# One operation on the whole scan state in place of two on its halves

## The chip, the core and the metric

The kernel runs on one core of a Trainium2 chip. The metric is the time of one execution on the device in microseconds (us). The engines are named as the profile names them: PE (matmuls), PEld (the loading of their weights), DVE (the vector engine), ACT (the scalar engine), POOL (GpSimd) and SP (which issues most of the DMAs). Each runs its own instruction stream in order, and they are held together by semaphores alone.

## The reference

A block with two parts: a selective state-space scan with conditioning by a modulation vector, and then a mixture of eight experts with two taken for each token. The part that matters here is the scan over 256 time steps, for 32 sequences, 128 channels `d` and 32 states `n` each:

```
def step(state, inp):
    x_t, dt_t, B_t, C_t = inp
    A_bar = jnp.exp(dt_t[:, :, None] * A[None])
    B_bar = dt_t[:, :, None] * B_t[:, None, :]
    state = jnp.clip(state * A_bar + B_bar * x_t[:, :, None], -10.0, 10.0)
    y = jnp.einsum('bn,bdn->bd', C_t, state)
    return (state, y)
```

Because of the clip, a step needs the whole result of the step before it, so the 256 steps run one after the other. Around the scan stand layer norms, the projections `xz`, `dt`, `B`, `C` and `out`, a convolution of four taps, the routing, and the feed-forward layers of the experts.

## The kernel before, in words

The 256 time steps are cut into 16 rounds (`c`) of 16 steps (`k`). In each round six stages work on six different chunks of 16 x 32 tokens at once: `norm` two rounds ahead of the scan, `prep` one ahead, `scan`, `post` one behind, `ffn` two and `moe` three behind. The first two rounds of the scan therefore run without `ffn` and `moe`, the first of them without `post` too, and the last ones without `norm` or `prep`. Everything beside the scan is laid between the scan's operations by hand: the table `WORK` (L70) and the lists in the bodies of the engines say what goes in which of the 16 steps.

The state of the scan is 128 partitions (4 sequences x 32 states) by 1024 columns (8 groups of sequences x 128 channels). In PSUM it is the tile `scan_ps`, four banks of which 256 columns each are used; in SBUF it is `state`, which has two buffers. A step is a chain of four operations on it, called T, D, A and C below, and a fifth, R, that reads it:

- **T**, `turn_decays` (PE, L1423): eight transposes put the decays of the step into `scan_ps`, one for each group.
- **D**, `decay_state` (DVE, L1039): `scan_ps` times the state of the step before, back into `scan_ps`.
- **A**, `add_inputs` (PE, L1443): eight matmuls of 32 rows add the inputs. Each is two instructions in the trace.
- **C**, `clip_state` (DVE, L1048): clips `scan_ps` into `state`.
- **R**, `read_out` (PE, L1462): eight matmuls form `y` of the step before.

With `HALVES = 2` each of T, D, A and C is done in two pieces of four groups (two banks, 512 columns) and with one semaphore count for each piece: T of a half waits for C of that half in the step before, D of a half for T of that half, and so on. Groups 0 to 3 are the first half, 4 to 7 the second.

The streams of the two engines that carry the scan are, in step `k`:

- PE: A(k), R(k-1), the work at place "a" of the step, T(k+1), the products of the experts' first layer (`UPS`, L59) and the work at place "b", then A(k+1). What stands between T(k+1) and A(k+1) is called the **b work** below, what stands between R and T the **a work**.
- DVE: D(k), the other vector work of the step (the **middle work**), C(k), and in steps 0 to 3 and 10 some vector work behind C.

The middle work by step: index of the two largest logits (1), marking (2), ranks (3), experts (4), `dt` (5, 6), `b_tok` and the moments of `x` (7), the moments of `o` and the gated shared output (8), normalisations (9, 10, 13), moments (12), the shares of the two experts and the first weighing (14), the second weighing and a copy (15).

The lines that the change reaches through the constant are the loops over halves:

```
for i in range(HALVES):                                             # L1035, D
    dve.wait_ge(decay_turned, HALVES * n + i + 1)
    ...
for i in range(HALVES):                                             # L1418, T
    ...
        pe.wait_ge(state_done, HALVES * (n - 1) + i + 1)
    for g in range(i * HG, (i + 1) * HG):
...
    for g in [*range(i * HG, (i + 1) * HG, 2), *range(i * HG + 1, (i + 1) * HG, 2)]:   # L1440, A
```

Other waits on `added`, `decay_turned` and `state_done` are multiples of `HALVES` and mean whole steps (SP L471, POOL L532, ACT L767 and L804, PE L1451, L1609, L1625).

Of the kernel before, what the change touches and what calls it, by code (L numbers as in the profile page):

```python
# [41 lines left out]
FT = F // P  # L42
EX = E + 1
ROWS = 32
HALVES = 2
HG = BG // HALVES
HBUF = 2
BATCHES, PER = 4, 4
# [91 lines left out]
def adaln_block(nc, x, in_w, in_b, conv_w, conv_b, a_log, b_w, b_b, c_w, c_b, dt_w, dt_b, out_w, out_b,  # L140
                ln_g, ln_beta, wg, w_ffn, c_t, wmod, out, slots_in, slots_out):
    ctx = ExitStack()
    with ctx:
# [239 lines left out]
        def _(sp):  # L383
# [58 lines left out]
            def body(c):  # L442
# [27 lines left out]
                if c == CH - 1:  # L470
                    sp.wait_ge(decay_turned, HALVES * (T * c + SPT))  # L471
                    for e in range(E):
# [26 lines left out]
        def _(pool):  # L499
# [28 lines left out]
            def b_half(half, q):  # L528

                pool.wait_ge(b_kept, q + 1)  # L530
                if not isinstance(q, int) or q >= 1:
                    pool.wait_ge(added, HALVES * (T * (q - 1) + HT * (half + 1)))  # L532
                for j in (2 * half, 2 * half + 1):
# [207 lines left out]
        def _(act):  # L741
# [20 lines left out]
            def decays(half, q, n0, n1):  # L762

                if n0 == 0:
                    act.wait_ge(dt_done, q + 1)
                    if not isinstance(q, int) or q >= 1:
                        act.wait_ge(decay_turned, HALVES * (T * (q - 1) + HT * (half + 1)))  # L767
                for n in range(n0, n1):
# [32 lines left out]
            def dtx_half(half, q):  # L801

                if not isinstance(q, int) or q >= 1:
                    act.wait_ge(added, HALVES * (T * (q - 1) + HT * (half + 1)))  # L804
                nc.scalar.activation(dtx_tok[:, 2 * half:2 * half + 2, :],
# [128 lines left out]
        def _(dve):  # L934
# [97 lines left out]
            def decay_state(k, c):  # L1032

                n = T * c + k
                for i in range(HALVES):  # L1035
                    dve.wait_ge(decay_turned, HALVES * n + i + 1)
# [671 lines left out]
```

## Time and profile before

| | |
|---|---|
| median of 3 runs | 1254.14 us (1253.75 to 1254.43) |
| the profiled execution | 1254.28 us, its span 1252.5 us |
| mean granted clock of TensorE | 0.971 |
| PE busy | 1145.4 us, 91% of the span |
| DVE busy | 1017.5 us, 81% |
| ACT busy | 819.2 us, 65% |
| POOL busy | 786.7 us, 63% |

Busy time is the time in which an engine has an instruction under way; matmuls overlap in their pipeline, so that a busy PE need not be at its peak. Some 60 us lie ahead of the scan's first step, and some 75 us behind its last one. The granted clock of TensorE has two levels in this trace, 1.0 (2.4 GHz) and 0.5 (1.2 GHz).

### The profile page before, as it was taken

To read this page: it belongs to the slowest core of one execution; us is meant where nothing else is said; L and a number is where in the kernel's file an instruction comes from. 1 tells how busy PE (TensorE), PEld (TensorE's weight loads), DVE (VectorE), ACT (ScalarE), POOL (GpSimd) and SP (SyncE) were. 2 spreads that over 40 slices of the span, in tenths; PEclk is the share of its full clock that TensorE was granted. 3 is DMA by queue.
4 is the path that set the end of the run, shared out by engine and by line. 5 is a ranking of instruction groups with operands and counts; after the bars stand their busy time and mean duration, and the time that the engine had idled before them with its cause. 6 is when DMAs were issued, how large, how long until landed. Compare 5 with 4: busy or idle time off the path is not lost.

```text
span 1252.5 us, 36511 instructions
## 1 busy us (share of the span) xinstructions
PE 1145.4 (91%) x13874; PEld 909.4 (73%) x13874; DVE 1017.5 (81%) x2537; ACT 819.2 (65%) x1654; POOL 786.7 (63%) x715
## 2 busy tenths in 40 slices
PE   2398888999999999999999999999999999999998
PEld 1266666878778786878778787877878687877876
DVE  4277889797988889898988989798898989787753
ACT  1674837776677768677676777667776867764432
POOL 3633366576686767767676767677676766646350
PEclk7599999999999999999999999999999999999999
DMA  4000003425143433524244342524444341524600
GB/s 127 18 2 11 2 19 105 117 79 157 51 149 111 129 116 106 154 56 156 79 136 120 119 128 77 162 56 137 115 134 119 102 147 39 175 69 136 192 20 18
DMA packets 135198, 123.48 MB, mean 99 GB/s; under 512 B 13936, under 2 KB 101488, under 8 KB 135024
## 3 DMA queue, kind: packets, MB, share of 16 engines
q1 hardware_dynamic: 126560, 105.78, 28.4%
q0 software_dynamic: 7168, 14.69, 4.0%
q8 instruction: 110, 1.80, 0.6%
q10 hardware_dynamic: 1296, 0.68, 0.2%
q14 instruction: 64, 0.52, 0.1%
HBM read 92.79 MB, written 28.31 MB: 97 GB/s over the span
## 4 chain that ended last, share of the span: by engine, by line
PE 76%; DVE 14%; issue 5%; ACT 3%; POOL 1%; DVEq 1%; SPq 0%; DMA 0%; POOLq 0%; ACTq 0%
PE scan_ps L1423 20%; PE scan_ps L1443 13%; PE work L1530 10%; PE y_ps L1462 8%; PE up_ps L1573 6%; PE work L1469 5%; DVE state L1048 4%; PE scan_ps L1632 3%; DVE scan_ps L1039 2%; ACT decay L771 2%; PE up_ps L1569 2%; DVE rt L1226 1%; PE work L1491 1%; PE scan_ps L1617 1%; PE up_ps L1617 1%
## 5 line engine op out<-in xcount | busy, mean ns | idle before, releaser
L771 ACT ACTIVATE decay<-dt,neg_a 128x256 f32<-128x256 f32 x1024 | 425.1, 497 | 1.1 <-DVE dt L1078 0.5
L1048 DVE TENSOR_SCALAR state<-scan_ps 128x512 f32<-128x512 f32 x512 | 328.8, 684 | 77.6 <-PE scan_ps L1443 75.3
L1039 DVE TENSOR_TENSOR scan_ps<-scan_ps,state 128x512 f32<-128x512 f32 x512 | 332.5, 694 | 62.9 <-PE scan_ps L1423 59.1
L1423 PE MATMUL scan_ps<-ident,decay 128*128 128x128 f32 x2048 | 300.1, 284 | 49.1 <-DVE state L1048 44.1
L1423 PEld LDWEIGHTS scan_ps<-ident,decay 128*128 128x128 f32 x2048 | 227.8, 143 | 103.8 <-DVE state L1048 66.3
L1443 PE MATMUL scan_ps<-dtx_tok,b_rows 32*128 32x128 f32 x4096 | 217.9, 297 | 9.1 <-DVE scan_ps L1039 9.1
L1443 PEld LDWEIGHTS scan_ps<-dtx_tok,b_rows 32*128 32x128 f32 x4096 | 166.4, 186 | 82.3 <-DVE scan_ps L1039 59.8
L1462 PE MATMUL y_ps<-state,c_diag 128*32 128x128 f32 x4096 | 164.9, 279 | 0.0
L592 POOL DMA_INDIRECT slots_in<-h,place x112 | 111.5, 996 | 69.5 <-issue 44.3
L534 POOL TENSOR_TENSOR b_rows<-b_tok,row_mask 128x1024 f32<-128x1024 f32 x64 | 120.9, 1912 | 17.8 <-PE scan_ps L1443 17.8
L544 POOL DMA_INDIRECT yg<-slots_out,place x112 | 108.3, 967 | 37.2 <-issue 30.9
L1462 PEld LDWEIGHTS y_ps<-state,c_diag 128*32 128x32 f32 x4096 | 96.2, 109 | 30.9 <-issue 0.2
L782 ACT ACTIVATE hid<-up_ps 128x512 f32<-128x512 f32 x140 | 80.7, 596 | 55.6 <-PE up_ps L1573 35.1
L1573 PE MATMUL up_ps<-xg_t,w_batch 128*128 128x128 f32 x896 | 111.5, 278 | 1.9 <-DMA w_batch<-in_w_ffn 0.9
L790 ACT ACTIVATE xg_t<-work 128x512 f32<-128x512 f32 x56 | 33.5, 598 | 121.7 <-PE work L1469 92.1
L1530 PE MATMUL work<-w_batch,hid 128*128 128x128 f32 x896 | 110.5, 276 | 0.0
L1573 PEld LDWEIGHTS up_ps<-xg_t,w_batch 128*128 128x128 f32 x896 | 104.3, 192 | 5.8 <-issue 5.1
L1530 PEld LDWEIGHTS work<-w_batch,hid 128*128 128x128 f32 x896 | 104.4, 192 | 0.9 <-issue 0.2
L757 ACT ACT_TABLE_LOAD x52 | 66.7, 1283 | 0.9
L575 POOL TENSOR_TENSOR cv<-cv,scratch 128x512 f32<-128x512 f32 x48 | 61.1, 1273 | 3.8
L523 POOL TENSOR_TENSOR ve<-mv,eps_t 128x4 f32<-128x4 f32 (+1 forms) x48 | 9.8, 203 | 77.6 <-DVE mv L967 68.5
L782 ACT ACT_TABLE_LOAD x42 | 53.9, 1283 | 0.7
(188 smaller groups left out, 1539.8 us busy)
## 6 DMA issues: line engine op xcount, KB each, us to landing
w_batch<-in_w_ffn SPq DMA_DIRECT2D x224, 256.0 KB
xg<-slots_in SPq DMA_DIRECT2D x56, 256.0 KB, 3.4
slots_out<-yo SPq DMA_DIRECT2D x56, 256.0 KB, 3.2
x_in<-in_x SPq DMA_DIRECT2D x64, 64.0 KB, 2.4
x_res<-in_x SPq DMA_DIRECT2D x64, 64.0 KB, 3.5
out_y<-base SPq DMA_DIRECT2D x64, 64.0 KB, 1.8
slots_in<-xg SPq DMA_DIRECT2D x4, 512.0 KB, 6.1
decay<-in_w_ffn SPq DMA_DIRECT2D x8, 256.0 KB, 4.3
```

Source lines behind the costliest of these rows:

```text
L534: last = nc.gpsimd.tensor_tensor(b_rows[:, j, :, :, :], b_tok[:, j, :].unsqueeze(1).unsqueeze(3).broadcast_to([P, ROWS // BQ, N, BQ]), row ...
L544: nc.gpsimd.indirect_dma_start(yg[:, i, j, :], None, slots_out[q % 2][:, :], bass.IndirectOffsetOnAxis(ap=place[:, q % 2, i * NT + j:i * N ...
L592: nc.gpsimd.indirect_dma_start(slots_in[q % 2][:, :], bass.IndirectOffsetOnAxis(ap=place[:, q % 2, i * NT + j:i * NT + j + 1], axis=0), h2 ...
L771: nc.scalar.activation(decay[:, groups, n, :], dt[:, q % 2, tokens].rearrange("p (g b) -> p g b", b=BQ), ACT.Exp, scale=neg_a[:, n:n + 1]) ...
L782: nc.scalar.activation(hid[:, n % HBUF, f, :], up_ps[f][:, :], ACT.Gelu).then_inc(gelu_done[f], 1)
L1039: nc.vector.tensor_tensor(half_of(i), half_of(i), rows_of_state(k + 1, i), ALU.mult).then_inc(decayed, 1)
L1048: nc.vector.tensor_scalar(rows_of_state(k, i), half_of(i), -CLIP, CLIP, ALU.max, ALU.min).then_inc(state_done, 1)
L1423: last = nc.tensor.matmul(scan_ps[:, g // 2, g % 2 * D:(g % 2 + 1) * D], decay[:, at // BQ, :, :].rearrange("p n b -> p (n b)"), ident[:, ...
L1443: last = nc.tensor.matmul(scan_ps[:, g // 2, g % 2 * D:(g % 2 + 1) * D], b_rows[strip, j, at // BQ, :, :].rearrange("p n b -> p (n b)"), d ...
L1462: last = nc.tensor.matmul(y_ps[rows(tile), k // SPT, :], blocks[:, at:at + NB], state[:, k % 2, g * D:(g + 1) * D], start=(place == 0), st ...
L1530: last = nc.tensor.matmul(work[:, u * D:(u + 1) * D], hid[:, n % HBUF, f, u * P:(u + 1) * P], w[:, F + f * D:F + (f + 1) * D], start=(f == ...
L1573: last = nc.tensor.matmul(up_ps[f][:, u * P:(u + 1) * P], w_batch[:, m % 2, u, f * P:(f + 1) * P], xg_t[:, u * P:(u + 1) * P], start=True, ...
```

## The change

One constant is changed, from two halves to one. Each of the loops above then runs once, over eight groups and 1024 columns, and each semaphore counts one for each step.

```
-HALVES = 2
+HALVES = 1
 HG = BG // HALVES
```

On DVE, the vector work of steps 6 to 8 in a full round stood like this (D is L1039, C is L1048; between them `b_tok` and the moments of `x`, the middle work of step 7):

```order
L1048 TENSOR_SCALAR state<-scan_ps 128x512 [waits y_done,added]
L1048 TENSOR_SCALAR state<-scan_ps 128x512 [waits added]
L1039 TENSOR_TENSOR scan_ps<-scan_ps,state 128x2x256 [waits state_done,decay_turned] x2
L1094 TENSOR_TENSOR b_tok<-work,b_b_row 128x128 [waits rows_done1,work_full]
L964 BN_STATS bn1<-x_in 128x6 [waits b_kept,x_loaded]
L964 BN_STATS bn1<-x_in 128x6 x4
L967 BN_AGGR mv1<-bn1 128x2 x5
L1048 TENSOR_SCALAR state<-scan_ps 128x512 [waits y_done,added]
L1048 TENSOR_SCALAR state<-scan_ps 128x512 [waits added]
```

and stands now like this:

```order
L1048 TENSOR_SCALAR state<-scan_ps 128x1024 [waits y_done,added]
L1039 TENSOR_TENSOR scan_ps<-scan_ps,state 128x4x256 [waits state_done,decay_turned]
L1094 TENSOR_TENSOR b_tok<-work,b_b_row 128x128 [waits rows_done1,work_full]
L964 BN_STATS bn1<-x_in 128x6 [waits b_kept,x_loaded]
L964 BN_STATS bn1<-x_in 128x6 x4
L967 BN_AGGR mv1<-bn1 128x2 x5
L1048 TENSOR_SCALAR state<-scan_ps 128x1024 [waits y_done,added]
```

Nothing is moved past anything else; two operations with a wait each have become one of double width with one wait.

On PE, the stretch from T to A around the products of the experts' first layer in step 13 stood like this (T is L1423, the products are L1573, A is L1443; `decayed` is what D counts, `state_done` what C counts):

```order
L1423 MATMUL scan_ps<-ident,decay 128x128 [waits state_done]
L1423 MATMUL scan_ps<-ident,decay 128x128 x3
L1423 MATMUL scan_ps<-ident,decay 128x128 [waits state_done]
L1423 MATMUL scan_ps<-ident,decay 128x128 x3
L1573 MATMUL up_ps0<-xg_t,w_batch 128x128 [waits gelu_done0,w_loaded1,work_read]
L1573 MATMUL up_ps0<-xg_t,w_batch 128x128 x3
L1573 MATMUL up_ps1<-xg_t,w_batch 128x128 [waits gelu_done1]
L1573 MATMUL up_ps1<-xg_t,w_batch 128x128 x3
L1443 MATMUL scan_ps<-dtx_tok,b_rows 128x128 [waits decayed]
L1443 MATMUL scan_ps<-dtx_tok,b_rows 128x128 x3
L1443 MATMUL scan_ps<-dtx_tok,b_rows 128x128 [waits decayed]
L1443 MATMUL scan_ps<-dtx_tok,b_rows 128x128 x3
```

and stands now like this:

```order
L1423 MATMUL scan_ps<-ident,decay 128x128 [waits state_done]
L1423 MATMUL scan_ps<-ident,decay 128x128 x7
L1573 MATMUL up_ps0<-xg_t,w_batch 128x128 [waits gelu_done0,w_loaded1,work_read]
L1573 MATMUL up_ps0<-xg_t,w_batch 128x128 x3
L1573 MATMUL up_ps1<-xg_t,w_batch 128x128 [waits gelu_done1]
L1573 MATMUL up_ps1<-xg_t,w_batch 128x128 x3
L1443 MATMUL scan_ps<-dtx_tok,b_rows 128x128 [waits decayed]
L1443 MATMUL scan_ps<-dtx_tok,b_rows 128x128 x7
```

The number of matmuls is the same; two waits of eight are gone from each step's T and A, and those that are left wait for the whole state. Within A the groups are now taken in the order 0, 2, 4, 6, 1, 3, 5, 7 where it was 0, 2, 1, 3, 4, 6, 5, 7: the strips of 32 rows that follow one another are four different ones, not two. ACT, POOL and SP have the same instructions in the same order.

## Rows read from the trace of the kernel before

**Rows 1.** The page: busy time by engine, and the chain that ended last by engine.

```profile
PE 1145.4 (91%) x13874; PEld 909.4 (73%) x13874; DVE 1017.5 (81%) x2537; ACT 819.2 (65%) x1654; POOL 786.7 (63%) x715
...
PE 76%; DVE 14%; issue 5%; ACT 3%; POOL 1%; DVEq 1%; SPq 0%; DMA 0%; POOLq 0%; ACTq 0%
```

**Rows 2.** The page's groups of C and D: busy, mean ns | idle before, releaser.

```profile
L1048 DVE TENSOR_SCALAR state<-scan_ps 128x512 f32<-128x512 f32 x512 | 328.8, 684 | 77.6 <-PE scan_ps L1443 75.3
L1039 DVE TENSOR_TENSOR scan_ps<-scan_ps,state 128x512 f32<-128x512 f32 x512 | 332.5, 694 | 62.9 <-PE scan_ps L1423 59.1
```

**Rows 3.** Windows, rounds 0, 1, 7, 8: length, busy PE, PEld, DVE, ACT, POOL, granted clock, DMA.

```profile
60.00:119.40 59.40, 53.96 (x657) 40.81 (x656) 46.42 (x85) 35.92 (x80) 20.60 (x18) 0.93 0.02 6
119.40:180.60 61.20, 53.24 (x688) 39.61 (x686) 51.55 (x114) 37.20 (x83) 32.41 (x29) 1.00 0.04 11
...
538.50:609.70 71.20, 67.94 (x869) 54.73 (x867) 62.75 (x152) 50.90 (x104) 51.30 (x47) 1.00 0.39 116
609.70:682.20 72.50, 69.25 (x868) 56.24 (x867) 62.96 (x151) 50.78 (x104) 51.19 (x47) 0.98 0.38 114
```

**Rows 4.** Timeline of PE, steps 9 and 10: start, length, operation; T, b work, A, R.

```profile
652.54 1.04 PE L1423 MATMUL scan_ps<-ident,decay 128*128 128x128 f32 x8
653.41 2.03 PE L1573 MATMUL up_ps<-xg_t,w_batch 128*128 128x128 f32 x16
655.37 0.74 PE L1443 MATMUL scan_ps<-dtx_tok,b_rows 32*128 32x128 f32 x16
656.04 0.64 PE L1462 MATMUL y_ps<-state,c_diag 128*32 128x128 f32 x16
```

**Rows 5.** Timeline of DVE: D of step 5, C of step 5, D of step 6.

```profile
630.38 1.30 DVE L1039 TENSOR_TENSOR scan_ps<-scan_ps,state 128x512 f32<-128x512 f32 x2
...
632.50 1.28 DVE L1048 TENSOR_SCALAR state<-scan_ps 128x512 f32<-128x512 f32 x2
633.94 1.30 DVE L1039 TENSOR_TENSOR scan_ps<-scan_ps,state 128x512 f32<-128x512 f32 x2 [0.15 <-PE scan_ps L1423]
```

**Rows 6.** Timeline of PE: A in step 1, T in steps 6, 7 and 14.

```profile
614.51 1.31 PE L1443 MATMUL scan_ps<-dtx_tok,b_rows 32*128 32x128 f32 x16
...
636.84 1.25 PE L1423 MATMUL scan_ps<-ident,decay 128*128 128x128 f32 x8 [0.19 <-DVE state L1048]
...
641.68 1.94 PE L1423 MATMUL scan_ps<-ident,decay 128*128 128x128 f32 x8 [1.51 <-DVE state L1048]
...
676.93 1.25 PE L1423 MATMUL scan_ps<-ident,decay 128*128 128x128 f32 x8 [1.25 <-DVE state L1048]
```

**Rows 7.** Timeline of DVE: middle work of steps 3, 7, 9, 14, 15, and some C.

```profile
623.53 0.48 DVE L1246 TENSOR_TENSOR over<-counts,limits 128x288 bf16<-128x288 f32 x1
...
625.38 1.29 DVE L1048 TENSOR_SCALAR state<-scan_ps 128x512 f32<-128x512 f32 x2
...
638.94 0.29 DVE L1094 TENSOR_TENSOR b_tok<-work,b_b_row 128x128 f32<-128x128 f32 x1
...
640.88 1.25 DVE L1048 TENSOR_SCALAR state<-scan_ps 128x512 f32<-128x512 f32 x2
...
649.73 1.36 DVE L972 TENSOR_SCALAR h<-x_in,mv,rstd 128x128 f32<-128x128 f32 x5
...
672.41 1.39 DVE L1226 TENSOR_SCALAR rt<-rt 128x4 f32<-128x4 f32 x1
...
676.19 1.27 DVE L1048 TENSOR_SCALAR state<-scan_ps 128x512 f32<-128x512 f32 x2
...
678.82 1.13 DVE L1290 SCALAR_TENSOR_TENSOR yg<-yg,shares 128x128 f32<-128x128 f32 x4
```

**Rows 8.** Timeline of POOL, step 14: two operations on `b_rows`.

```profile
671.86 3.78 POOL L534 TENSOR_TENSOR b_rows<-b_tok,row_mask 128x1024 f32<-128x1024 f32 x2
```

**Rows 9.** Groups of DVE by form: a product from PSUM of 128 columns.

```profile
L1170 DVE TENSOR_TENSOR yz<-work,z_act 128x128 f32<-128x128 f32 x60 | 13.3, 283 | 0.5 <-PE work L1469 0.5
```

**Rows 10.** Windows, behind step 7's stand in round 8, columns as in rows 3.

```profile
641.70:645.10 3.40, 3.40 (x17) 3.40 (x18) 2.57 (x7) 0.16 (x1) 2.37 (x3) 0.51 0.92 345
```

## The prediction, made before the changed kernel was run

> **What bounds the kernel now.** I read the page's busy times and its chain first. PE is busy for 91% of the span and carries 76% of the chain that ended last, DVE 14% [rows 1]: for most of the time the kernel runs at the pace of PE's stream, and DVE's work on the state lies beside it. Next the two groups that the change doubles in width. Before its 1024 operations C and D, DVE stood 77.6 and 62.9 us in all, nearly always for PE's A or T [rows 2]; 140 us over some 1117 us of scan is little, so each side mostly finds its operand ready. Then windows by round, which give the figure that the sum is made against: a full round takes 71.2 us at full clock and 72.5 us where the clock fell once; round 0 takes 59.4 and round 1 61.2 us [rows 3]. Five of the sixteen rounds read 0.98 like the last of these. A full round is 4.45 us for each step.
>
> Last the timeline, for how a step is made. PE goes T, b work, A, R, a work, without a gap in a step with experts' products [rows 4]: 652.54, 653.41, 655.37, 656.04. That works because of the halves: while DVE is on the second half of D or C, PE is on the first half's A or T, and the other way round. Where C of step 5 ends, D of step 6 starts 0.16 us later (632.50 + 1.28 to 633.94), though eight transposes lie between [rows 5]: four of them ran under the second half of C, and four under the first half of D.
>
> **What the change removes.** Two halves back to back take 1.28 to 1.30 us [rows 5]. One operation of 1024 columns is not in the trace. A product from PSUM takes 283 ns for 128 columns and 694 for 512 [rows 2, 9], which is 1.07 ns a column. From below, 1024 columns without any start-up are 1.10 us; from above, twice 0.694 is 1.39 us. The slope gives 0.694 + 512 x 1.07 ns = 1.24 us. I take 1.23 for D and, as C's half is 10 ns shorter, 1.22 for C, since the slope comes from the same kind of operation. That saves 0.07 us twice a step, 36 us of DVE in 256 steps, if DVE were what a step waits for.
>
> The Trainium skill says both things of such a change (Perfetto Trace Analysis, Optimizing Scalar/DVE Operations): larger operations raise throughput where the engine is saturated, and where it is not, but causes gaps on others, breaking instructions up lets work complete sooner. By its 125 ns for an access to PSUM the first half would give, as an estimate, 256 x 2 x 0.125 = 64 us off, 1190 us. Rows 2 say which half holds here: DVE waits for PE before both operations, so it isn't saturated.
>
> **What it adds: four waits in a row.** With one piece, T waits for all of C, D for all of T, A for all of D, and C for all of A. Nothing of the chain runs beside the chain any more. Its links:
>
> - D 1.23 and C 1.22.
> - A 0.74, as the sixteen instructions take when both halves are ready [rows 4]. Where the halves came one behind the other it is 1.31 [rows 6], and the second half of D trails the first by 1.30 - 0.69 = 0.61 [rows 2, 5], so one half alone takes 0.70. Four strips in turn in place of two can thus win little: 0.70 to 0.74.
> - T 1.09. It lasts 1.04 when it runs on from other work, and its transposes are issued in 653.41 - 652.54 = 0.87 [rows 4], 0.11 each. After a stand its first half takes 0.65: 1.25 [rows 6] less the 0.60 by which C's second half trails (1.28 - 0.68). Four more are 0.44.
> - Four hand-overs, 0.19 together: in rows 5, C's end (633.78) to D's start is 0.16, with the rest of a T between, and T of step 6 starts at 636.84 after a stand of 0.19 for a C that was under way. No row isolates one; 0.05 each is an estimate from there, with 0.02 and 0.10 as its ends.
>
> A step is then at least 1.23 + 0.74 + 1.22 + 1.09 + 0.19 = **4.47 us**, against some 3.4 to 3.6 for the light steps now (633.94 - 630.38 is 3.56 [rows 5]). In such a step all else is hidden: R starts 0.67 after A (656.04 - 655.37 [rows 4]), lasts 0.64 and lies under C with the a work, and the b work lies under D.
>
> Three things make a step longer than that.
>
> First, b work that outlasts D. T's last transpose ends 0.28 after its issue (1.04 - 0.87 + 0.11), D ends 0.05 + 1.23 later, and A may start after another 0.05, 1.61 in all. The b work starts 0.11 after that last issue, so what is over 1.50 us shows. Products of experts take 1.96 (655.37 - 653.41 [rows 4]), those of the second layer 1.88 by the same reading. Steps 10 to 13 grow by 0.46, 0.38, 0.46 and 0.38: 1.68.
>
> Second, middle work that outlasts A. DVE starts it 0.08 before D's end (0.69 against 0.61), and C could start 0.05 + 0.74 + 0.05 behind that end: what is over 0.92 us pushes C. It is 1.85 in step 3 (623.53 to 625.38), 1.94 in step 7 (638.94 to 640.88), 1.36 in step 9, 3.78 in step 14 (672.41 to 676.19) and 1.83 in step 15 (678.82 to the next C) [rows 7]; steps 2 and 8 read in the same way have 1.47 and 1.90. In step 14 an operation on four columns takes 1.39 us, and a second one like it is as slow: they end together with POOL's two operations on `b_rows`, 671.86 to 675.64 [rows 7, 8]. POOL's pair follows step 13's normalisation, so it slides with the longer step by less than DVE's does; I take 0.44 off, 3.34. The seven excesses are 0.55, 0.93, 1.02, 0.98, 0.44, 2.42 and 0.91: 7.25.
>
> Third, work behind C. At most it is step 2's, four products of rows 9 one after the other and a copy, some 1.1 us; T and its two hand-overs take 1.19, so it costs nothing.
>
> A full round: 16 x 4.47 + 1.68 + 7.25 = 80.45 us against 71.2, so +9.2. Fourteen rounds: +129. Round 0 has only step 7's and 9's excess, 71.5 + 1.5 = 73.0, +13.6; round 1 has a little vector work of `post` more (steps 8, 10, 12, 13), 74.0, +12.8. Together **+155 us**. The 60 us before the scan and the 75 behind it have none of the four operations.
>
> **The clock.** In steps 7 and 14 PE stands 1.51 and 1.25 us before T [rows 6]. The stand of step 7 is there in all full rounds, and in five of them the clock fell to 0.5 behind it: 0.51 over the next 3.4 us [rows 10]. A round with a fall costs 72.5 - 71.2 = 1.3 us. Now step 7 has two stands, 0.6 before A and 1.7 before T, and step 14 one of 2.2. I take a fall in each round at step 7, in half of them at step 14, and a few in the light rounds 0 and 1: 25, twenty more than now, at 1.25: +25 us. From below: none more, 0. From above: three in each full round and one in two steps of rounds 0 and 1, 58, which is 53 more, +66.
>
> The sum is made against the profiled execution: 1254.3 + 155 + 25 = 1434 us; the median of the runs, 1254.1, is the same within 0.2.
>
> **The rivals.**
>
> *The clock falls often.* Every step now has two stands of PE. The Trainium skill warns of just that (TensorE: Matmul & The Clock Gate, A second HAM failure mode): short idle times between groups of matmuls make the clock swing between its two levels. Against it: the stand of 1.25 us in step 14 brought no fall [rows 6]. With 58 falls it is 1254 + 155 + 66 = 1475 us.
>
> *Step 14 comes apart from POOL.* If DVE's two small operations no longer meet `b_rows`, they take some 0.2 us each, the excess falls from 2.42 to about 0.4 and fourteen rounds give back 28: 1406 us. For it: the places of both move. Against: POOL's pair is tied to step 13's normalisation and lasts 3.78.
>
> *Only the light steps pay.* If A with four strips at once, and T, were much shorter than read, the steps with experts' products would stay at PE's pace, 4.5 to 4.65, and the middle work would find room: the round is then 71.2 plus 1.0 for each of some five light steps, +5: 1254 + 14 x 5 + 26 = 1350 us. Against: a half's A alone is no shorter than 0.70.
>
> *DVE is what a step waits for.* Then A and T are covered by DVE's other work, and only the saved 36 us show: 1218 us, faster. It decides where middle work is over 0.92 us and the work behind C over 1.2 in the same step; seven steps have the first, none the second. And rows 2 show DVE standing, not working, in 140 us.
>
> *A no-change* would need the halves to be no use now; rows 5 show them at work in every step.
>
> **How the numbers follow.** Forecast 0.72, with 1400 to 1462 as its own range (clock falls from 5 to 40, hand-overs at either end). Frequent falls 0.11, step 14 apart from POOL 0.09, only light steps 0.05, DVE the bound 0.02, no change 0.01. The range takes in the second and third cases: 1388 to 1480. D and C at their upper end, 1.39 and 1.37, would add up to 0.31 a step, 80 us; that is outside, as the slope from 128 to 512 columns speaks against it. A change under 0.2% can't be told from none here; faster is 0.02, same 0.01, slower 0.97.
>
> **What would show it.** In the profile after: D and C 256 times each at 1.22 to 1.24 us; DVE's stand before C and D several times 140 us, released by PE; T waiting for C in almost all steps, where now it does in few; light steps (4, 5) at 4.4 to 4.5 us; step 14 near 6.9; PE's share of the chain lower and DVE's far higher, towards a half; full rounds near 80 to 82 us; more than five windows at half clock. It is wrong if D or C is over 1.3 us, if A takes over 0.8, if the light steps stay under 4.2, or if full rounds come under 77.

## The result, and the profile after

The changed kernel takes 1480.7 us (median of 4 runs, 1480.36 to 1482.42) against 1254.29 us before: a ratio of 1.1799, 95% interval 1.1783 to 1.1815. It is 226 us slower; the forecast was 180 us slower. The median lies outside the 1400 to 1462 given for the forecast itself and 0.7 us above the upper end, 1480, of the range that takes in two rivals. The profiled execution took 1482.4 us, its span 1480.7.

The page, busy time and the chain that ended last, answers to [rows 1]:

```profile
PE 1192.7 (81%) x13874; PEld 939.6 (63%) x13874; DVE 991.3 (67%) x2025; ACT 823.7 (56%) x1654; POOL 784.2 (53%) x715
...
PE 49%; DVE 39%; issue 8%; ACT 2%; POOL 1%; DVEq 1%; SPq 0%; DMA 0%; POOLq 0%; ACTq 0%
```

PE executes the same 13874 matmuls and is 47 us longer at it, DVE is 26 us shorter. DVE's share of the chain went from 14% to 39%: two engines now take turns on one path. The page's groups of D, T, C and A (busy, mean ns | idle before, releaser) answer to [rows 2]:

```profile
L1039 DVE TENSOR_TENSOR scan_ps<-scan_ps,state 128x1024 f32<-128x1024 f32 x256 | 315.4, 1232 | 311.9 <-PE scan_ps L1423 311.9
L1423 PE MATMUL scan_ps<-ident,decay 128*128 128x128 f32 x2048 | 315.3, 303 | 161.8 <-DVE state L1048 156.4
L1048 DVE TENSOR_SCALAR state<-scan_ps 128x1024 f32<-128x1024 f32 x256 | 312.4, 1220 | 81.5 <-PE scan_ps L1443 78.6
L1443 PE MATMUL scan_ps<-dtx_tok,b_rows 32*128 32x128 f32 x4096 | 196.6, 308 | 77.5 <-DVE scan_ps L1039 68.8
```

Each of the four stands for the one before it in the chain: D for T, T for C, C for A, A for D. DVE stands 393 us before C and D where it stood 140. Windows of rounds 0, 1, 7 and 9, columns as in [rows 3]:

```profile
61.20:147.10 85.90, 60.21 (x653) 43.88 (x653) 44.37 (x53) 36.32 (x80) 21.65 (x18) 0.70 0.02 4
147.10:230.30 83.20, 58.86 (x688) 43.44 (x689) 49.75 (x83) 37.29 (x82) 31.14 (x28) 0.77 0.03 8
...
648.20:730.00 81.80, 68.82 (x870) 55.11 (x868) 60.39 (x119) 51.16 (x103) 50.91 (x47) 0.98 0.33 101
...
815.30:901.40 86.10, 72.99 (x867) 58.78 (x868) 61.62 (x119) 51.18 (x103) 51.33 (x47) 0.92 0.33 96
```

Two things are in these rows. A full round takes 81.8 or 86.1 us instead of 71.2, and the granted clock is lower: 0.92 in round 9, 0.70 and 0.77 in the light rounds 0 and 1. The trace has 31 falls of the clock to half in the scan, some 205 us of half clock together; before, there were five of 3.4 us. Both kernels also begin the scan at half clock, for its first 8 to 10 us, which is not counted as a fall.

A light step of round 9, first DVE (D, C, the next D), then PE (A, R, T); start, length, operation, idle time before:

```profile
835.65 1.23 DVE L1039 TENSOR_TENSOR scan_ps<-scan_ps,state 128x1024 f32<-128x1024 f32 x1 [0.79 <-PE scan_ps L1423]
837.73 1.23 DVE L1048 TENSOR_SCALAR state<-scan_ps 128x1024 f32<-128x1024 f32 x1
840.14 1.23 DVE L1039 TENSOR_TENSOR scan_ps<-scan_ps,state 128x1024 f32<-128x1024 f32 x1 [1.19 <-PE scan_ps L1423]
```

```profile
836.93 0.73 PE L1443 MATMUL scan_ps<-dtx_tok,b_rows 32*128 32x128 f32 x16 [0.46 <-DVE scan_ps L1039]
837.59 0.65 PE L1462 MATMUL y_ps<-state,c_diag 128*32 128x128 f32 x16
839.01 1.09 PE L1423 MATMUL scan_ps<-ident,decay 128*128 128x128 f32 x8 [0.77 <-DVE state L1048]
```

Put together, the step reads D 835.65 to 836.88, A 836.93 to 837.66, C 837.73 to 838.96, T 839.01 to 840.10, the next D at 840.14: 4.49 us, with hand-overs of 0.04 to 0.07; none of T, D, A and C runs beside another. In [rows 5] the time from one D to the next was 3.56.

Step 7 of round 9 and what follows it, in windows (columns as above):

```profile
852.60:855.90 3.30, 2.37 (x11) 2.40 (x12) 1.18 (x2) 0.00 (x0) 2.76 (x4) 0.51 0.43 143
855.90:859.40 3.50, 3.50 (x22) 3.27 (x25) 2.47 (x10) 0.00 (x0) 1.21 (x2) 0.50 0.00 0
...
862.90:868.80 5.90, 4.15 (x58) 3.47 (x57) 4.71 (x8) 3.29 (x5) 2.37 (x3) 1.00 0.34 100
```

and D of steps 7 to 10 on DVE's timeline, with T of step 7, the products behind it and A of step 8 on PE's:

```profile
849.13 1.23 DVE L1039 TENSOR_TENSOR scan_ps<-scan_ps,state 128x1024 f32<-128x1024 f32 x1 [1.19 <-PE scan_ps L1423]
855.51 1.23 DVE L1039 TENSOR_TENSOR scan_ps<-scan_ps,state 128x1024 f32<-128x1024 f32 x1 [2.12 <-PE scan_ps L1423]
862.32 1.23 DVE L1039 TENSOR_TENSOR scan_ps<-scan_ps,state 128x1024 f32<-128x1024 f32 x1 [1.19 <-PE scan_ps L1423]
868.77 1.23 DVE L1039 TENSOR_TENSOR scan_ps<-scan_ps,state 128x1024 f32<-128x1024 f32 x1 [1.19 <-PE scan_ps L1423]
```

```profile
853.53 1.94 PE L1423 MATMUL scan_ps<-ident,decay 128*128 128x128 f32 x8 [1.81 <-DVE state L1048]
855.26 3.62 PE L1530 MATMUL work<-w_shared,hid 128*128 128x128 f32 x16
858.81 1.02 PE L1443 MATMUL scan_ps<-dtx_tok,b_rows 32*128 32x128 f32 x16
```

PE stands 1.81 us before T, the clock goes to half for 6.8 us (852.6 to 859.4), T of step 7 takes 1.94 instead of 1.09 and A of step 8 1.02 instead of 0.73. From D to D the three steps take 6.38, 6.81 and 6.45; in the same round of e6 below, without this fall, they take 5.51, 5.66 and 4.88, and the sixteen products take 1.95 instead of 3.62. One such fall costs 3.6 us here.

The last 1.6 of these 3.6 us are lost in step 9, when the clock is back at 1.00 (862.90 to 868.80). DVE comes to its five normalisations of that step later than without the fall, and now an operation of POOL on `base` runs beside them. The changed kernel, then e6, where it comes behind them:

```profile
863.47 2.99 DVE L972 TENSOR_SCALAR h<-x_in,mv,rstd 128x128 f32<-128x128 f32 x5
864.29 1.30 POOL L623 TENSOR_TENSOR base<-base,x 128x512 f32<-128x512 f32 x1
```

```profile
843.45 1.36 DVE L983 TENSOR_SCALAR h<-x_in,mv,rstd 128x128 f32<-128x128 f32 x5
845.46 1.28 POOL L634 TENSOR_TENSOR base<-base,x 128x512 f32<-128x512 f32 x1
```

So it is in all nine rounds of the changed kernel with a fall of 6.8 us at step 7: 2.93 to 3.10 us for the normalisations, and 1.36 in rounds 6 and 7, where that fall lasted 3.4 us. That it is POOL's operation which holds them is read from this; no run changes that alone. Round 7, with this one fall, lost 0.9 us to it (81.8 against 80.9 in e6 below). Before, a fall at the same place lasted 3.4 us and cost 1.3 [rows 3, 10].

Step 14, round 6, on DVE: the small operation on four columns took 0.82 us, and 1.39 before [rows 7]:

```profile
637.39 0.82 DVE L1226 TENSOR_SCALAR rt<-rt 128x4 f32<-128x4 f32 x1
638.46 1.61 DVE L1230 TENSOR_TENSOR shares<-rt,shares 128x4 f32<-128x4 f32 x1
```

### The profile page after: what moved, and what is told of

It reads as the page before. It is cut to its first block, busy times and chain, and to the rows that moved or that the text cites. A ratio compares the mean times of both kernels' runs of the same rounds, so it can differ in the third digit from the quotient of the medians.

```text
span 1480.7 us, 35744 instructions
## 1 busy us (share of the span) xinstructions
PE 1192.7 (81%) x13874; PEld 939.6 (63%) x13874; DVE 991.3 (67%) x2025; ACT 823.7 (56%) x1654; POOL 784.2 (53%) x715
## 4 chain that ended last, share of the span: by engine, by line
PE 49%; DVE 39%; issue 8%; ACT 2%; POOL 1%; DVEq 1%; SPq 0%; DMA 0%; POOLq 0%; ACTq 0%
PE scan_ps L1423 21%; DVE state L1048 20%; DVE scan_ps L1039 9%; PE scan_ps L1443 9%; PE work L1530 6%; PE up_ps L1573 4%; DVE h L972 2%; PE scan_ps L1632 2%; PE up_ps L1569 2%; DVE bn L964 2%; PE y_ps L1462 1%; ACT decay L771 1%; PE scan_ps L1617 1%; PE up_ps L1617 1%; PE work L1491 1%
## 5 line engine op out<-in xcount | busy, mean ns | idle before, releaser
L1039 DVE TENSOR_TENSOR scan_ps<-scan_ps,state 128x1024 f32<-128x1024 f32 x256 | 315.4, 1232 | 311.9 <-PE scan_ps L1423 311.9
L1423 PE MATMUL scan_ps<-ident,decay 128*128 128x128 f32 x2048 | 315.3, 303 | 161.8 <-DVE state L1048 156.4
L1423 PEld LDWEIGHTS scan_ps<-ident,decay 128*128 128x128 f32 x2048 | 250.7, 155 | 226.7 <-DVE state L1048 182.0
L1048 DVE TENSOR_SCALAR state<-scan_ps 128x1024 f32<-128x1024 f32 x256 | 312.4, 1220 | 81.5 <-PE scan_ps L1443 78.6
L1443 PE MATMUL scan_ps<-dtx_tok,b_rows 32*128 32x128 f32 x4096 | 196.6, 308 | 77.5 <-DVE scan_ps L1039 68.8
L1443 PEld LDWEIGHTS scan_ps<-dtx_tok,b_rows 32*128 32x128 f32 x4096 | 146.6, 196 | 159.8 <-DVE scan_ps L1039 127.2
L1462 PE MATMUL y_ps<-state,c_diag 128*32 128x128 f32 x4096 | 171.9, 288 | 0.1
L782 ACT ACTIVATE hid<-up_ps 128x512 f32<-128x512 f32 x140 | 80.7, 596 | 82.4 <-PE up_ps L1573 55.5
L1462 PEld LDWEIGHTS y_ps<-state,c_diag 128*32 128x32 f32 x4096 | 99.7, 112 | 33.1 <-issue 3.6
L1573 PE MATMUL up_ps<-xg_t,w_batch 128*128 128x128 f32 x896 | 109.2, 275 | 0.0
L1530 PEld LDWEIGHTS work<-w_batch,hid 128*128 128x128 f32 x896 | 108.9, 199 | 0.2 <-issue 0.2
L1573 PEld LDWEIGHTS up_ps<-xg_t,w_batch 128*128 128x128 f32 x896 | 104.5, 192 | 0.0
L630 POOL TENSOR_TENSOR o<-o,gate_g 128x512 f32<-128x512 f32 x15 | 19.1, 1274 | 78.9 <-DVE o L972 78.9
```

Of the source, the lines that this page charges most:

```text
L782: nc.scalar.activation(hid[:, n % HBUF, f, :], up_ps[f][:, :], ACT.Gelu).then_inc(gelu_done[f], 1)
L1039: nc.vector.tensor_tensor(half_of(i), half_of(i), rows_of_state(k + 1, i), ALU.mult).then_inc(decayed, 1)
L1048: nc.vector.tensor_scalar(rows_of_state(k, i), half_of(i), -CLIP, CLIP, ALU.max, ALU.min).then_inc(state_done, 1)
L1423: last = nc.tensor.matmul(scan_ps[:, g // 2, g % 2 * D:(g % 2 + 1) * D], decay[:, at // BQ, :, :].rearrange("p n b -> p (n b)"), ident[:, ...
L1443: last = nc.tensor.matmul(scan_ps[:, g // 2, g % 2 * D:(g % 2 + 1) * D], b_rows[strip, j, at // BQ, :, :].rearrange("p n b -> p (n b)"), d ...
L1462: last = nc.tensor.matmul(y_ps[rows(tile), k // SPT, :], blocks[:, at:at + NB], state[:, k % 2, g * D:(g + 1) * D], start=(place == 0), st ...
```

## The experiments

The theory: what was two interleaved chains is now one, T, D, A, C in a row (about 170 us), and PE's new stands make its clock fall (about 50 us). The rivals: the width itself is what costs (a longer operation, or four strips in one A), the loss belongs to one of the two operations, or the falls only go along with the loss and cost nothing of their own. The kernel before ran beside each batch: 1255.8, 1255.4 and 1254.6 us. "Step" is from D's start to the next D's start.

**e1_after_filled.** The changed kernel, with PE's stands filled by matmuls of an all-zero tile, added into the open sums of `y`. They change no value.

```diff
+FILL_A = {1: 1, 3: 3, 4: 3, 5: 1, 6: 3, 7: 5, 8: 1, 13: 1, 14: 8}
+FILL_B = {15: 2, 3: 2, 4: 2, 5: 1, 6: 1}
...
+            def add_zeros(place, k, c):
+                if k == 0 or not active("scan", c):
+                    return
+                pe.wait_ge(zeros_set, 1)
+                for _ in range(fills(place, k, c)):
+                    nc.tensor.matmul(y_ps[:, (k - 1) // SPT, :], cond[:, :], ident[:, :], start=False, stop=True,
+                                     skip_group_check=True)
...
+                    add_zeros("a", k, c)
...
+                    add_zeros("b", k, c)
```

> The changed kernel with extra matmuls by a zero matrix (they add 0 to the part of y_ps that R has just written) in PE's stands, in steps 1 to 15 of the scan: about 70% of each stand before T and before A is filled, 1 to 8 matmuls of about 0.21 us. The work of the kernel is otherwise the same. Theory (four waits in a row cost some 160 us and the rest of the +226 is the clock, which falls because PE stands): the clock falls seldom, light steps stay at 4.5 us and the others at 4.9 to 6.7, full rounds about 81 us, and the time is 1415 to 1430 us. Rival (the whole +226 is the row of waits and the falls are a by-product that hides in PE's stands): 1475 to 1490 us. Rival (the filling gets in the way of T and A): over 1490 us.

Measured: 1428.89 us (1427.51 to 1429.57), ratio 1.1384 (1.1365 to 1.1403), granted clock 0.998, with one fall left in the scan. Its windows, rounds 0, 1 and 9, D of steps 7 to 10 (D's line is L1057 here), and T in step 0 of round 0:

```profile
61.70:139.00 77.30, 66.74 (x827) 54.35 (x828) 44.15 (x54) 36.36 (x80) 21.25 (x18) 1.00 0.02 5
139.00:215.00 76.00, 66.47 (x862) 54.52 (x860) 49.30 (x82) 37.42 (x82) 31.47 (x28) 1.00 0.04 9
...
783.60:864.80 81.20, 75.58 (x936) 62.16 (x935) 60.31 (x119) 51.20 (x103) 50.88 (x47) 1.00 0.35 102
```

```profile
816.98 1.23 DVE L1057 TENSOR_TENSOR scan_ps<-scan_ps,state 128x1024 f32<-128x1024 f32 x1 [1.18 <-PE scan_ps L1441]
822.48 1.23 DVE L1057 TENSOR_TENSOR scan_ps<-scan_ps,state 128x1024 f32<-128x1024 f32 x1 [1.25 <-PE scan_ps L1441]
828.14 1.23 DVE L1057 TENSOR_TENSOR scan_ps<-scan_ps,state 128x1024 f32<-128x1024 f32 x1 [1.19 <-PE scan_ps L1441]
833.09 1.23 DVE L1057 TENSOR_TENSOR scan_ps<-scan_ps,state 128x1024 f32<-128x1024 f32 x1 [1.25 <-PE scan_ps L1441]
```

```profile
65.69 1.97 PE L1441 MATMUL scan_ps<-ident,decay 128*128 128x128 f32 x8 [0.93 <-DVE state L1066]
```

PE did more work (936 matmuls a round for 867) and the kernel became 52 us faster. Steps 7 to 9 are 5.50, 5.66 and 4.95. The falls cost time of their own; what is left, 173 us over before, is but for the one fall left (3.6 us) not theirs. The 1.00 of round 0 leaves out its start: T takes 1.97 us there, as long as in the changed kernel at half clock (1.94 in step 7 above), though the record of this run shows no half clock.

**e2_d_whole** and **e3_c_whole.** One of the two operations on the whole state, the other in halves. T and A stay in halves, and each piece waits for the pieces it needs. The edit of e2; e3 has `2, 2, 2, 1`:

```diff
-HALVES = 1
-HG = BG // HALVES
+TURNS, ADDS, DECAYS, CLIPS = 2, 2, 1, 2
+def upto(i, mine, theirs):
+    return -(-(i + 1) * theirs // mine)
...
-                for i in range(HALVES):
-                    dve.wait_ge(decay_turned, HALVES * n + i + 1)
+                for i in range(DECAYS):
+                    dve.wait_ge(decay_turned, TURNS * n + upto(i, DECAYS, TURNS))
...
-                for i in range(HALVES):
-                    pe.wait_ge(decayed, HALVES * n + i + 1)
+                for i in range(ADDS):
+                    pe.wait_ge(decayed, DECAYS * n + upto(i, ADDS, DECAYS))
```

> Only D works on the whole state; T, A and C stay in two halves. Theory (waits in a row): T's and D's overlap is lost, A's, C's and T's is kept: a light step is D 1.23 + A 0.74 + both halves of C 1.28 + T's second half 0.65 + hand-overs 0.2 = 4.1 us, steps with experts' products at PE's pace of about 4.65, full rounds 75 to 76 us without falls, with 10 to 25 falls of the clock: 1335 to 1365 us. Rival (each wide operation costs the same, half of the +226): 1367 us. Rival (only C's width matters): 1255 to 1275 us.

> Only C works on the whole state; T, D and A stay in two halves (both halves of T then wait for the whole of C). Theory (waits in a row): D's second half runs beside A's first, a light step is 4.1 us, but steps with experts' products stay at 4.88, since T, b work, A and the whole of C stand in a row there: full rounds 76.5 to 77 us without falls, and 1350 to 1385 us, some 18 us above the kernel with D whole. Rival (each wide operation costs the same): as the kernel with D whole, within 5 us. Rival (only D's width matters): 1255 to 1275 us.

Measured: e2 1344.65 us, ratio 1.0713 (1.0695 to 1.0731); e3 1384.09 us, 1.1033 (1.1007 to 1.106). The group of the operation made whole (D is L1047, C is L1057) and a round's window, first e2:

```profile
L1047 DVE TENSOR_TENSOR scan_ps<-scan_ps,state 128x1024 f32<-128x1024 f32 x256 | 315.3, 1231 | 181.8 <-PE scan_ps L1433 181.2
```

```profile
434.90:510.60 75.70, 68.18 (x869) 53.94 (x868) 61.87 (x135) 50.94 (x103) 50.95 (x47) 1.00 0.36 110
```

then e3, with the window of a round without and of one with a fall:

```profile
L1057 DVE TENSOR_SCALAR state<-scan_ps 128x1024 f32<-128x1024 f32 x256 | 312.6, 1221 | 104.2 <-PE scan_ps L1454 99.4 <-DVE base L1120 1.3 <-PE y_ps L1473 0.2
```

```profile
368.50:445.60 77.10, 68.11 (x870) 54.84 (x868) 60.94 (x136) 50.95 (x103) 51.28 (x48) 1.00 0.36 108
445.60:525.40 79.80, 69.62 (x868) 56.35 (x867) 62.71 (x135) 50.97 (x103) 51.06 (x46) 0.98 0.35 104
```

A fall-free round grows by 4.5 us with D whole and by 5.9 with C whole, 10.4 together, against 9.7 with both: nearly additive, so the loss belongs to neither alone. The light step is 4.09 in either. C whole is dearer in the steps with experts' products (4.94 against 4.49 to 4.61), since T then comes late as a whole and the b work with it. e3 came out 39 us above e2 where some 18 were expected: 19 us are those longer rounds (1.3 x 14), and most of the rest is the clock, which fell at step 7 in every second round (79.7 against 77.0). In those rounds, too, the normalisations of step 9 ran beside POOL's operation on `base` and took 3.06 to 3.08 us instead of 1.36.

**e4_before_filled.** The same zeros in the kernel before, in the stand of step 7 alone:

```diff
+def fills(place, k, c):
+    return 5 if place == "a" and k == 7 and active("norm", c) else 0
```

> The kernel before with five extra matmuls by a zero matrix in step 7 of rounds 0 to 13, between R and T, where PE stands for 1.5 us; nothing else is changed. Theory (the five falls of the clock come from that stand): no fall in the scan, five rounds 1.3 us shorter, 1247 to 1249 us. Rival (they come from elsewhere or cost nothing): 1253 to 1256 us.

Measured: 1251.59 us, ratio 0.9975 (0.9959 to 0.9991). The five falls are gone and full rounds read 71.2 to 71.4, but it is some 3 us short of what was expected. Steps 4 and 6 read 3.46 and 3.63 where before read 3.39 and 3.59, and a new fall came in round 0 (61.4 us from its first D to the next round's), window:

```profile
98.60:105.40 6.80, 6.77 (x47) 5.47 (x48) 3.71 (x6) 3.08 (x8) 6.72 (x5) 0.50 0.16 45
```

**e7_before_filled2.** e4 with the wait for the zero tile made once instead of twice in every step but the first, and a few zeros in the stands of rounds 0 and 1:

```diff
+FILL = {0: {"a": {7: 5, 9: 2}, "b": {8: 1, 9: 1, 10: 1, 11: 1, 12: 1, 13: 1, 14: 1}},
+        1: {"a": {7: 5, 8: 2, 9: 2, 12: 2, 15: 3}, "b": {}}}
...
-                pe.wait_ge(zeros_set, 1)
+                if (c, k, place) == (0, 1, "a"):
+                    pe.wait_ge(zeros_set, 1)
```

> The kernel before with zero matmuls in step 7 as in the run before this one, with one wait for the zero matrix in place of one in every step, and a few zero matmuls more in the light rounds 0 and 1, where the clock fell once in that run. Theory: no fall in the scan, steps 4 and 6 back at 3.39 and 3.59, so 1245 to 1249 us, 6 to 9 us under the kernel before. Rival (the zero matmuls cost as much as they give): 1250 to 1256 us.

Measured: 1247.39 us (1246.68 to 1248.25), ratio 0.9937 (0.9924 to 0.9951). Windows of rounds 0 and 8:

```profile
60.90:119.50 58.60, 56.53 (x683) 43.68 (x683) 46.46 (x85) 35.92 (x80) 20.30 (x17) 1.00 0.02 6
...
606.90:678.10 71.20, 69.25 (x879) 55.95 (x878) 62.80 (x152) 50.90 (x104) 51.33 (x47) 1.00 0.40 116
```

No fall is left in the scan, and steps 4 and 6 are back at 3.39 and 3.59. This is faster than both kernels.

**e5_two_ops_whole_waits.** D and C as two operations of 512 columns, as before, but T and A in one piece, so that every wait is for the whole state. It parts the width of DVE's operations from the waits; A stays in one piece, with four strips in turn. The edit, against e2:

```diff
-TURNS, ADDS, DECAYS, CLIPS = 2, 2, 1, 2
+TURNS, ADDS, DECAYS, CLIPS = 1, 1, 2, 2
```

> D and C are two operations of 512 columns each again, but every wait is for the whole state as in the changed kernel (T waits for both halves of C, both halves of D for all of T, A for both halves of D, C for all of A). Theory (the waits in a row cost the time, not the width of the operations): D becomes 1.30 in place of 1.23 and C 1.28 in place of 1.22, which shows in light steps and in those with long vector work (some 0.13 us each, eleven of sixteen) and half of it in the others: 20 to 35 us more than the changed kernel, 1490 to 1520 us, light steps at 4.60 to 4.63. Rival (an operation over four banks and 1024 columns is what hurts): back to 1255 to 1300 us.

Measured: 1476.61 us, ratio 1.1788 (1.1741 to 1.1836). The rival that the width of DVE's operations costs falls: with the old width the loss is all there. That of the four strips falls by A itself, 0.73 us in the changed kernel against 0.74 [rows 4]. A light step and the window of round 9 without a fall:

```profile
842.06 1.30 DVE L1047 TENSOR_TENSOR scan_ps<-scan_ps,state 128x512 f32<-128x512 f32 x2 [0.80 <-PE scan_ps L1433]
...
846.68 1.30 DVE L1047 TENSOR_TENSOR scan_ps<-scan_ps,state 128x512 f32<-128x512 f32 x2 [1.19 <-PE scan_ps L1433]
```

```profile
821.90:904.30 82.40, 67.58 (x868) 53.74 (x868) 61.88 (x152) 51.19 (x103) 50.96 (x47) 1.00 0.34 101
```

The step is 4.62 (842.06 to 846.68), the two start-ups saved by the width are worth 0.13 a step, 1.5 a round, as expected. Yet the time came out below the expectation, and can't be told from that of the changed kernel (1.1799, 1.1783 to 1.1815). In rounds 2 to 14 falls cost 13 us over a fall-free 82.4 (43 us over 80.9 in the changed kernel): the longer step met fewer of them.

**e9_two_ops_filled.** e5 with the zeros of e1, to see whether that was the reason: the edit is e5's line and e1's.

> Two operations each for D and C with waits for the whole state, as in the fifth run, and the zero matmuls of the first run in PE's stands. Theory (the fifth run was not slower than the changed kernel only because its clock fell less often in the full rounds; its steps are longer): with hardly any falls in either, it is slower than the first run by what full rounds without a fall differ, 82.4 - 80.9 = 1.5 us a round, some 20 to 28 us in all: 1447 to 1460 us. Rival (the width of the operations makes no difference to the time at all): 1425 to 1433 us.

Measured: 1451.57 us, ratio 1.1567 (1.1547 to 1.1588), granted clock 1.000:

```profile
797.10:879.80 82.70, 75.80 (x936) 62.21 (x936) 61.86 (x152) 51.18 (x103) 50.96 (x47) 1.00 0.34 100
```

With the clock held in both but for e1's one fall, two operations are 22.7 us slower than one (1451.57 less 1428.89), 1.5 a round as their steps say. So e5's miss was the clock's.

**e6_after_fill7.** The changed kernel with five zeros in step 7 alone.

```diff
+def fills(place, k, c):
+    return 5 if place == "a" and k == 7 else 0
```

> The changed kernel with five extra matmuls by a zero matrix (adding 0) in step 7 alone, between R and T. Theory (the clock's dearest falls are those behind step 7's stand, since T and A, which are now in the row of waits, run at half clock there): steps 7 to 9 of the full rounds come to 5.5, 5.7 and 4.9 as in the kernel with all stands filled, some 3.7 us less in ten to twelve rounds; the falls at steps 14 to 2 and in rounds 0 and 1 stay: 1432 to 1455 us. Rival (the falls just move to the next stand): 1470 to 1485 us.

Measured: 1449.61 us, ratio 1.1541 (1.151 to 1.1573), 31 us faster than the changed kernel. Windows of rounds 8 and 9:

```profile
714.80:797.80 83.00, 71.77 (x878) 57.34 (x878) 60.07 (x119) 51.18 (x103) 51.44 (x47) 0.96 0.34 100
797.80:878.70 80.90, 68.85 (x879) 54.96 (x878) 60.30 (x119) 51.18 (x103) 50.56 (x47) 1.00 0.35 103
```

Steps 7 to 9 are 5.51, 5.66 and 4.88 in nearly all full rounds, and the sixteen products of step 7 take 1.95:

```profile
836.45 1.95 PE L1551 MATMUL work<-w_shared,hid 128*128 128x128 f32 x16
```

Round 8 still has falls, at its start and in step 14; 21 are left in the scan. The stand of step 7 alone thus made up more than half of the 52 us that e1 gave back.

**e8_quarters_a2.** The other direction: T, D and C in four pieces, A in two. The edit, against e2:

```diff
-TURNS, ADDS, DECAYS, CLIPS = 2, 2, 1, 2
+TURNS, ADDS, DECAYS, CLIPS = 4, 2, 4, 4
```

> The other way from the kernel before: T, D and C in four pieces of 256 columns, A in two as before. Theory (waits in a row, and DVE's start-up for each operation): a piece of 256 takes about 0.42 us and trails the one before by 0.34, so D and C take 1.45 each, 0.15 more than two halves; T's first piece takes 0.43 in place of 0.65; the steps with long vector work lose 0.1 to 0.2, light ones 0 to 0.2, those at PE's pace nothing: 1255 to 1285 us. Rival (each finer piece goes on giving what the halves gave against the whole): under 1245 us.

Measured: 1254.82 us, ratio 1.001 (0.9995 to 1.0024), no difference that can be told, and 0.2 us below the range given. Groups of D and C:

```profile
L1047 DVE TENSOR_TENSOR scan_ps<-scan_ps,state 128x256 f32<-128x256 f32 x1024 | 364.1, 422 | 17.2 <-PE scan_ps L1433 16.8
L1057 DVE TENSOR_SCALAR state<-scan_ps 128x256 f32<-128x256 f32 x1024 | 361.4, 415 | 80.3 <-PE scan_ps L1454 77.7 <-DVE base L1120 2.6
```

DVE works 64 us more and stands 43 us less than with halves [rows 2]; some steps gain (14: 6.32 for 6.41) and others lose (10: 4.90 for 4.61). A full round without a fall takes 71.32 from its first D to the next round's, against 71.15 before, so four pieces give no more overlap that shows in the time.

## Why the prediction came out as it did

**What holds by its own steps.** The mechanism and most links are as forecast, in the rows of the light step above: D 1.23 and C 1.23 (1.22 in the mean; the slope from 128 to 512 columns holds up to 1024), A 0.73 against 0.74, T 1.09, hand-overs 0.21 together against 0.19, a light step 4.49 against 4.47. The range of 1400 to 1462 does not follow from the ends named with it: hand-overs of 0.02 and 0.10 are -28 and +54 us by themselves. That it is the waits and not the width of DVE's operations is shown by e5; that both operations share in it, by e2 and e3.

**Full rounds.** Fall-free they take 80.9 us (e6's window) against 80.45. The b work makes steps 10 to 13 4.88 each (forecast 4.93 and 4.85). The middle work makes steps 3, 7 and 9 5.38, 5.51 and 4.88 (5.40, 5.49, 4.91); steps 2 and 8 are 0.4 and 0.2 longer than forecast, steps 14 and 15 0.1 shorter each. Step 14's four-column operation lost 0.57 us where 0.44 were taken off; that it comes apart from POOL wholly did not happen, since the second one still takes 1.61.

**Rounds 0 and 1** were under-sized: 77.3 and 76.0 in e1, without a fall, against 73.0 and 74.0. The forecast gave them the light step sixteen times and a few excesses; it left out that steps 0 and 1 of round 0 take 5.96 and 5.31, as they run at half clock (the 0.93 of round 0 in [rows 3]), and that step 14 has middle work in these rounds too (5.48 and 5.87). Over the fall-free rounds of e7 (58.6 and 61.2) that is +18.7 and +14.8 against +13.6 and +12.8.

**The chain's sum.** e1 is 181.5 us above e7, both nearly without falls. Of this, 4.6 are e1's own zeros and the waits for them (81.22 against 80.89 in a round, fourteen times) and 3.6 the one fall it kept, so the chain costs about 173 us; the forecast was 155. Of the gap 7 us are in rounds 0 and 1, 7 in the 0.5 us of a full round, and the rest in the last two rounds and ahead of the scan.

**The step that failed is the clock's.** The forecast was 25 falls at 1.25 us, twenty more than before: +25. The trace has 31, so the count was near. But their cost is 51.8 (changed kernel less e1) plus the 4.6 and the 3.6 that e1 itself carries: 60 us, 1.9 a fall; less the 8 us of before's own (1255.4 less 1247.4), **+52**. Counted round by round against rounds without a fall it is 62: 43 in rounds 2 to 14, 16 in rounds 0 and 1, 3 in the last. The 173 and the 52 add up to the 226 us by the way they are formed; what the runs show is how it divides.

What was mis-sized is how long the clock stays low. The 1.25 us were the price of a fall of 3.4 us [rows 3, 10], so the forecast had 25 x 3.4 = 85 us at half clock; the trace has 205, as many falls last 6.8 us and those of rounds 0 and 1 up to 20.5. For each microsecond at half clock the loss is not greater than before: 60 / 205 = 0.29, against 1.3 / 3.4 = 0.38. At step 7 a fall of 3.4 us costs 0.9 us (round 7), one of 6.8 costs 3.6, nine times over the scan: it reaches the products behind T and A of the next step, and the delay sets DVE's normalisations beside POOL, which is 1.6 us each time, some 14 of the 60. e6, which fills that stand alone, gives back 31 us. Why the falls last longer than before is not settled by these runs.

**The rivals.** "The clock falls often" gave 1475, closest to the measured time. Its 58 falls of 3.4 us are 197 us at half clock, near the 205 of the trace, which has them in fewer and longer falls; but its +66 is above the +52 found and its +155 for the chain below the 173, so that the sum is near in part by luck. "Only the light steps pay" falls by the product steps at 4.88; "DVE is what a step waits for" by 393 us of standing.

**What would show it.** D, C, the light steps, step 14 (6.74 for 6.9) and the windows at half clock are as said. T waits for C in nearly all steps (PE stands before it in 241 of 256, where it did in 84), 156 us. DVE's share of the chain rose to 39%, not quite to a half. Full rounds near 80 to 82 missed: rounds 2 to 14 take 84.2 in the mean, and 80.9 only where no fall comes.

The Trainium skill (Perfetto Trace Analysis, Optimizing Scalar/DVE Operations) says that breaking instructions up may let work complete sooner where the engine isn't saturated but makes others wait. The trace agrees for one piece against two (1.1799), and e8 shows no further gain from four (1.001). Its sentence on idle time between groups of matmuls (TensorE: Matmul & The Clock Gate, A second HAM failure mode) agrees as well: round 9 has a granted clock of 0.92 with its stands and of 1.00 with the stands filled in e1.

## What to carry to other kernels

Two pieces of an operation in a loop across two engines are not overhead to be merged away: they are what lets the engines work side by side, and a profile in which neither waits long for the other is the sign of it. Before merging, write the loop down as one row of links and compare its length with the step measured now; here that took the step from 3.5 to 4.5 us, whatever the width saved. And when a change makes TensorE stand in every iteration, forecast how long its clock stays low, not only how often it falls (31 falls for 25 here, but 205 us at half clock for 85), and look at what the delay sets beside another engine's work.

## What was not expected of the hardware

- Matmuls that compute nothing paid for themselves: with PE's stands filled by zeros the scan kept one fall of the clock in the changed kernel (e1) and none in the kernel before (e7), which gave 52 us in the changed kernel and 8 us (0.9937) in the kernel before.
- Which stands bring a fall is not a matter of length alone: e5 has the same waits as the changed kernel and longer steps, and lost 13 us to falls in rounds 2 to 14 where the latter lost 43. Why isn't settled by these runs.
- Five small normalisations on DVE took 2.93 to 3.10 us in place of 1.36 when an operation of POOL of 1.3 us ran beside them. The delay of a fall, not the change itself, brought the two together.
- Waits on a semaphore long since set are not quite free on PE: e4 has two more in each step but the first, and in full rounds differs from e7 in those alone. Six of its steps were 0.04 to 0.07 us longer and four 0.03 to 0.06 shorter; a whole round was 71.20 against 71.13.
